# Second product of unit u ahead of the first product of unit u+3 in the experts of a fused two-layer kernel

### What does this kernel compute?

```python
gate_logits = flat_x @ gate_w + gate_b            # 8 experts
raw_weights = jax.nn.softmax(gate_logits, axis=-1)
top_w, top_idx = jax.lax.top_k(raw_weights, 2)
gate_output = (one_hot(top_idx) * top_w[..., None]).sum(axis=-2)
h = jax.nn.gelu(jnp.einsum('td,edh->teh', flat_x, w1) + b1, approximate=False)   # 128 -> 512
expert_out = jnp.einsum('teh,ehd->ted', h, w2) + b2                              # 512 -> 128
combined = jnp.einsum('ted,te->td', expert_out, gate_output)
```

### What was edited?

In a step of the experts TensorE makes the second product of unit u before the transposes and the first product of unit u+3, no longer behind them. The work of the other engines and their order stay as they are.

```diff
                 for u in range(3):
                     hidden(u)
                 for u in range(UNITS):
+                    output(u)
                     if u % 2 == 0 and u // 2 + 3 < NT:
                         turn(u // 2 + 3)
                     if u + 3 < UNITS:
                         if (u + 3) % 4 == 0:
                             units(u + 3)
                         hidden(u + 3)
-                    output(u)
```

### What does the profiler show before the change?

One profiled execution on the slowest core, in us unless ns is written; L12 is line 12 of the kernel. 1 busy time (PEld: TensorE's weight loads), 2 busy tenths in 40 slices (PEclk: granted clock), 3 DMA queues, 4 the chain that ended last, 5 costly groups with the idle time before them and its releaser, 6 DMA issues.

```text
span 698.6 us, 16988 instructions
## 1 busy us (share of the span) xinstructions
PE 490.4 (70%) x6079; PEld 430.0 (62%) x6079; DVE 494.9 (71%) x1310; ACT 392.7 (56%) x718; POOL 279.3 (40%) x271
## 2 busy tenths in 40 slices
PE   4654977541498999999965592333129999999974
PEld 3443765311487999999824362333119999999972
DVE  1899656899699777766668247886885777776653
ACT  2205557733165677777548834456506777777753
POOL 9680001940599377434438000000225336744430
PEclk9786797865599999999985595555558999999996
DMA  9202029411111411100050000111101111110009
GB/s 190 93 18 52 1 68 300 133 36 36 29 23 26 143 45 48 31 26 25 29 137 0 0 2 0 36 36 37 36 12 38 27 23 47 48 29 26 26 27 271
DMA packets 34643, 38.64 MB, mean 55 GB/s; under 512 B 5446, under 2 KB 24036, under 8 KB 34564
## 3 DMA queue, kind: packets, MB, share of 16 engines
q1 hardware_dynamic: 28612, 27.69, 14.4%
q0 software_dynamic: 5376, 9.85, 5.3%
q10 hardware_dynamic: 576, 0.02, 0.1%
HBM read 23.09 MB, written 12.09 MB: 50 GB/s over the span
## 4 chain that ended last, share of the span: by engine, by line
PE 56%; DVE 26%; ACT 11%; issue 4%; DMA 2%; DVEq 0%; SPq 0%; POOL 0%; POOLq 0%; ACTq 0%
PE bank L1416 7%; PE bank L1417 6%; PE bank L1418 6%; PE bank L1438 6%; PE bank L1434 6%; PE bank L1435 6%; DVE slab_c L931 3%; PE bank L1345 3%; PE bank L1306 2%; PE bank L1490 2%; ACT slab_b L723 2%; PE bank L1346 2%; ACT xnf L681 2%; PE bank L1430 1%; DVE slab_b L1052 1%
## 5 line engine op out<-in xcount | busy, mean ns | idle before, releaser
L700 ACT ACTIVATE slab_c<-bank 128x512 f32<-128x512 f32 x198 | 118.3, 597 | 131.8 <-PE bank L1418 121.7
L1107 DVE SCALAR_TENSOR_TENSOR slab_c<-slab_c 128x512 f16<-128x512 f32 x198 | 144.1, 728 | 14.5 <-ACT slab_c L707 7.9
L1416 PE MATMUL bank<-slab_b,w1hi 128*128 x792 | 146.6, 222 | 8.9 <-issue 3.5
L1417 PE MATMUL bank<-slab_b,w1hi 128*128 x792 | 146.6, 222 | 0.0
L1418 PE MATMUL bank<-slab_b,w1lo 128*128 x792 | 146.6, 222 | 0.0
L707 ACT ACTIVATE slab_c<-slab_c 128x512 f16<-128x512 f32 x198 | 122.8, 621 | 0.0
L547 POOL DMA_INDIRECT land<-routed,inv x72 | 79.1, 1099 | 106.0 <-DVE inv L1069 57.3
L553 POOL DMA_INDIRECT expert_out<-slab_a,inv x72 | 82.7, 1149 | 93.9 <-DVE slab_a L1117 90.6
L1117 DVE SCALAR_TENSOR_TENSOR slab_a<-bank,gates,slab_a 128x128 f32 x198 | 69.1, 349 | 60.1 <-PE bank L1438 59.6
L1435 PE MATMUL bank<-w2lo,slab_c 128*128 x792 | 109.7, 219 | 0.0
L1434 PE MATMUL bank<-w2hi,slab_c 128*128 x792 | 109.7, 219 | 0.0
(11 more groups left out here) (272 smaller groups left out, 1041.2 us busy)
## 6 DMA issues: line engine op xcount, KB each, us to landing
routed<-rows SPq DMA_DIRECT2D x8, 612.0 KB, 3.6
slab_c<-expert_out SPq DMA_DIRECT2D x8, 576.0 KB, 7.3
slab_b<-in_x_dram SPq DMA_DIRECT2D x8, 288.0 KB, 6.9
slab_a<-in_x_dram SPq DMA_DIRECT2D x4, 576.0 KB, 10.6
slab_d<-slab_c SPq DMA_DIRECT2D x32, 72.0 KB, 2.0
slab_b<-in_L_ffn_w_dram SPq DMA_DIRECT2D x1, 2048.0 KB, 9.4
slab_d<-in_L_ffn_w_dram SPq DMA_DIRECT2D x1, 2048.0 KB, 8.7
out_dram<-slab_a SPq DMA_DIRECT2D x3, 576.0 KB, 3.7
```

Source lines behind the costliest of these rows:

```text
L700: nc.scalar.activation(ring_h[:, u % 3, :], bank_h[u % 4][:], ACT.Gelu, scale=1.0 / (XS * WS_))\
L1107: STT(out=ring_hlo[:, u % 3, :], in0=ring_h[:, u % 3, :], scalar=HS, in1=ring_hhi[:, u % 3, :], op0=ALU.mult, op1=ALU.subtract).then_inc(h ...
L1416: mm(hv, hi[c], xhi, start=True, stop=False)
L1417: mm(hv, hi[c], xlo, start=False, stop=False)
```

### How long did it take before?

| what | value |
|---|---|
| median time of 3 runs | 701.63 us (700.72 to 703.52) |
| profiled execution, its own time | 700.33 us |
| its span in the trace | 698.6 us |
| TensorE matmul busy | 490.4 us (70%) |
| TensorE weight load busy | 430.0 us (62%) |
| VectorE busy | 494.9 us (71%) |
| ScalarE busy | 392.7 us (56%) |
| GpSimd busy | 279.3 us (40%) |
| chain that ended last, by engine | PE 56%; DVE 26%; ACT 11%; issue 4%; DMA 2% |

### What happened to the run time?

Change in run time: +8.9%.

| what | before | after |
|---|---|---|
| median time | 701.55 us (696.58 to 703.52, 10 runs) | 763.57 us (760.49 to 766.9, 10 runs) |
| ratio to before | | 1.0887 [1.0856, 1.0918] |
| profiled execution, its own time / span | 700.33 / 698.6 us | 767.55 / 765.8 us |
| TensorE matmul busy | 490.4 us | 512.4 us |
| VectorE / ScalarE busy | 494.9 / 392.7 us | 491.7 / 392.7 us |

What follows compares the result with a forecast made beforehand. TensorE was taken to bound the two expert stages, busy 48.07 of 50 us. 198 units at 0.12 us give 24 us, plus about 2 for filling: 701.6 + 26 = 727.6 us; predicted 727, range 716 to 739.

Steps and rivals of the forecast that it cites:

- What holds TensorE up: Expert stages, second product: its last four matmuls reach the remainder before it is written, 0.24 us late with handoff.
- The term of 26 us with filling: Expert stages: 198 units at 0.12 us give 24 us, plus about 2 us for filling the two pipelines.
- The handoff: From VectorE's written remainder to TensorE's matmuls: some 0.1 us, an estimate, counted within the 0.24 us of lateness.
- That neighbouring waits share the lateness: Expert steps: a stretched step also moves the next one's sources, so two neighbouring waits make up 0.24 us, about 0.12 each.
- a second chain of the same price: New tile's transposes, VectorE's copies, then remainder: 1.42 us against 1.18 us of matmuls, 0.24 late every second step, overlapping.
- The 0.33 us from the transposes to VectorE: In the transpose chain: VectorE starts 0.33 us after the matmul group is issued, 253.39 to 253.72.
- TensorE's table loads absorb little, as the waits fall elsewhere: Expert steps: table loads, some 0.4 us every four steps, hide little of the lateness; no size given for this.
- The strongest way to the other side: Expert stages: faster remainder handover or table loads give late ScalarE time back, TensorE never starves, 702 us; same 0.05.

### Why the direction was right and the size wrong

The prediction said slower, and said why in one term: each second product comes one step earlier against its own first product, so ScalarE's and VectorE's results would be late, by about 0.24 us every second step, 24 us in all and 2 more for filling the pipelines, 727.6 us. Measured was 763.57, 1.0887 of before [1.0856, 1.0918].

**The main cause.** The 62 us are two things: late operands, and the register work of TensorE's own instruction stream (loading table entries, address arithmetic), which now stands open behind them. Late operands are the smaller: with constants in place of TensorE's table loads and address arithmetic, the old order took 687.02 us and the new one 715.69, so 28.7 us. The other 33.3 us (62.0 - 28.7) are the register work: it costs 14.3 us in the old order (701.35 - 687.02) and 47.9 in the new (763.57 - 715.69). That the late remainder is what exposes it was shown by taking away the wait for the remainder alone, with the new order and all register work kept: 711.62 us, 52 us back, more than the 28.7 of lateness. The trace of the changed kernel puts even more on the register work: the pauses behind the remainder matmuls grew by 44.4 us (16.1 to 60.5), those ahead of them by 13.4 (4.5 to 17.9). The two splits differ as an open gap also gives ScalarE and VectorE time: in four steps with transposes the waits for the remainder are 0.38 us with constants and 0.09 in the changed kernel, which has the gap of 1.02 us there. That the gap is what shortens them is argued, not shown.

**What holds TensorE up (right).** The trace before had the remainder made from 301.47 to 302.16 and the matmuls that would need it at 302.02. After, every second step waits 0.20 us for it (remainder matmuls 0.70 us behind the bias instead of 0.50), where 0.24 had been said. The term of 26 us with filling measured 28.7 between the two orders with constants; in the changed kernel itself the waits for the remainder grew by 13.4. The handoff was said to take 0.1 us and took 0.06 (340.81 to 340.87).

**That neighbouring waits share the lateness (right).** Steps alternate between waiting and not. In the trace with constants the two waits of a pair are 0.04 and 0.15 us in the steps without transposes.

**That the copies of the transposed tile give a second chain of the same price, which overlaps with the first (overlap right, one term right by luck).** With constants, the two waits of a pair are 0.05 and 0.14 us in steps with transposes, nearly the same as without, so the two don't add up. The 0.33 us from the transposes to VectorE was read off the wrong row: what VectorE started at 253.72 was an accumulation, released by the remainder matmuls before the transposes. In the changed kernel the transposes start at 299.10 and the copies at 299.41, so 0.31 us happens to be near it.

**"TensorE's table loads absorb little, as the waits fall elsewhere" (the step that failed).** They absorb nothing, they grow. The kernel before showed a gap of only 0.34 us at a table load, and the prediction took it ("some 0.4 us every four steps") for the whole price of the load; the sum has no term for register work. It was the part that queued matmuls did not cover. From the first load to the next first product the register work takes 1.25 us. Before, it started 0.76 us ahead of the remainder matmuls; after, the stream stops at those matmuls until their remainder is written, and the work starts only then: the gap at the table load grew from 0.34 to 1.02 us, and in the other waiting step a gap of 0.24 us appeared behind the remainder matmuls. Per four steps without transposes this is 0.9 us beside 0.4 us of waits. Moving only the table loads ahead of the second product, where matmuls of the first product ran while they were read, gave 25.4 us back (738.15 us). With the address arithmetic moved too, the 0.24 us gap was gone, but the time fell only to 733.52 us, as loads and addresses then stood open together ahead of the bias (pauses there 30.5 us instead of 20.4) and the waits for the remainder rose again (18.1 instead of 11.9).

The page "Advanced Engine Details and Errata" of the Trainium skill, section Sequencer Loop, lists as steps that the sequencer pushes an engine instruction into a queue, that the engine instruction waits for its semaphore, and that a control instruction starts executing. Read so that only the queued instruction waits and the sequencer goes on, the register work would have run while the remainder matmuls waited, the gap at the table load would have stayed near its 0.34 us and the time near 730 us, an estimate (701.55 + 28.7). The trace disagrees with that reading: in 190 steps no register instruction behind the remainder matmuls starts before their remainder is written, and the gap grew to 1.02 us. The measurement decides.

**The strongest way to the other side: a faster handover of the remainder, and table loads that give the late engines their time back, so that the time stays at 702 us (wrong).** The handover was in fact faster (0.06 us, not 0.1), but the waits for the remainder were there all the same, and the table loads cost time instead of hiding any: the lateness is worth 28.7 us even without them.

How the open register work splits, the trace shows for four steps without transposes: of the gap of 1.02 us the loads take 0.78 and the address arithmetic 0.24, and the other waiting step has 0.24 of arithmetic alone. Before, the four steps had 0.34 us open. What stays open is how the 33.3 us as a time split between the two, as an open gap and a wait can take each other's place: moving the arithmetic's gap away gave back only 4.6 us.

### What carries over to other kernels?

On an engine whose instruction stream holds register work, an idle "issue" time in the trace is a remainder, not the price of that work: before letting a new wait into such a loop, ask what the engine must do behind it before its next instruction, and add all of it that the instructions already released don't cover (here 1.25 us less 0.22). An operand that is ready just in time is enough to cause this, with no wait to be seen. To find the price, look up the register instructions' own starts in the trace, and put constants in their place in both orders. Where a late operand can't be avoided, place table loads ahead of a long run of instructions whose operands are ready, not right behind the instructions that need the late one.

### What did the runs show of the hardware?

- A wait of 0.20 us cost TensorE 0.44 us in the step around it, and the table load behind such a wait left TensorE idle for 1.02 us where it had been 0.34 us with operands in time. TensorE did not get to its register work before the operand of the matmuls ahead of it was written: never earlier than 0.058 us after the remainder's end in 190 steps, and within 0.07 us of it in 110 of them, also where the matmuls themselves started on time.
- Two table loads (four entries each) took 0.33 us each (the median) on TensorE, whether matmuls ran beside them or not, and 0.78 us together up to the address arithmetic; the arithmetic for a first product, with its semaphore instruction, took 0.47 us.
- Without any register work and with operands in time TensorE kept steps of 1.40 us (25 matmuls) without a gap; this was the old order with constants, 14.3 us faster than with register work.
- The granted clock stayed at 1.00 (2.4 GHz) from 300 to 350 us although TensorE's busy time fell from 48.07 to 43.18 of 50 us. Its mean was 0.816 over the 698.6 us before and 0.832 over the 765.8 us after. As it is either 1.00 or 0.50, that makes some 257 us at the lower level (1.2 GHz) in both, an estimate, so none of the 62 us is clock.
